# Alignment loops: the elementwise operation ahead of the lane shuffle, both ways

## The chip, the cores and the metric

One core of one Trainium2 chip. The metric is the device time of one execution of the whole program in microseconds; the kernel before takes 709.8 us (median of 3 runs, 707.68 to 717.93).

## What is computed

The reference is one decoder layer on x of shape (4, 1024, 256): a gated recurrence, then an alignment of a short context (4, 154, 256) with x by dynamic time warping, then a product in the frequency domain, each with a residual and a layer norm. The change lies in the alignment. Cut to what matters, for one of the four examples:

```
D = pairwise_euclidean(small, large)            # 154 x 1024
def col_step(left, inp):                        # forward: cumulated cost R
    d_ij, up, diag = inp
    r = d_ij + min(min(up, left), diag)
    return r, r
def step(carry, _):                             # backward: the cheapest path
    cd, cu, cl = R[i-1, j-1], R[i-1, j], R[i, j-1]
    choice = argmin([cd, cu, cl])               # diagonal, up or left
    ...
expanded = zeros((1024, 256)).at[j_idx].add(small[i_idx] * valid)
x = layernorm(x + expanded)
```

## The kernel before

The program is a sequence of blocks on one core, each written out by hand for every engine with semaphores between them: the recurrence, the projection and the distances, the alignment, and the output block, which adds the aligned context, takes the norms and writes the result.

In the alignment block the 154 rows of each example are treated as two halves of 77, one from the top and one from the bottom, and the 1024 columns are cut into 16 strips of LC = 64. Four examples, two halves and 16 strips make the 128 partitions ("lanes"). Strips are skewed: in step k lane w works at row k - w of its half, so 77 + 15 = STEPS = 92 steps take all lanes through. What crosses a strip's edge is one number per lane, and is moved to the neighbouring lane by a `stream_shuffle` of one column. This instruction appears in the profile as two, LOAD_MASK_SELECT and STREAM_SHUFFLE.

The forward step k, all on VectorE:

- wait for the scan before (s_row);
- shuffle (L1668): the last column of R[k] of each lane becomes the start value R[k+1, 0] of the next lane, from which the scan starts (s_edge);
- minimum (L1669): M = min(up, diagonal), 64 columns (s_min);
- in 12 of the steps (CHOOSE_AT), one of two comparisons over a whole chunk of steps (L1658, L1661), which TensorE later turns into flags of the path;
- scan (L1677): R[k+1] = min(M, left) + D along the 64 columns and one more. It stands behind its waits in this order:

```
if k in SKEW_AT:
    dve.wait_ge(s_d, SKEW_AT[k] + 1)     # k = 0, 2, 8, 16, ..., 88: ScalarE's copy of Dk
dve.wait_ge(s_min, k + 1)
if k >= 1:
    dve.wait_ge(s_edge, k)
```

After the last scan one more minimum (L1680) and a last pair of comparisons follow (L1658, L1661), then a short chain (L1685 to L1703) that finds where the halves meet.

The backward step k, from 92 down to 0, again on VectorE: wait for s_in, then s_back, then, in the first steps (k from 77), for ScalarE's flags F (s_f); scan (L1717) that walks the path through a row, S[k]; wait for it (s_path); shuffle (L1721) of its last column into S[k-1, 0] of the neighbouring lane (s_back); compare (L1722) that makes E[k-1], the places at which the row above may be entered (s_in). TensorE turns each four rows back (L1486, L1487), ScalarE copies them out (L1626, L1629) and places them (L1390). Behind both loops stands the output block (L1777 to L1868).

Of the kernel before, what the change touches and what calls it, by code (L numbers as in the profile page):

```python
# [5 lines left out]
ALU = mybir.AluOpType  # L6
# [942 lines left out]
LC = T // W  # L949
# [17 lines left out]
def view(t, off, *dims):  # L967

    return bass.AP(tensor=t.tensor, offset=t.offset + off, ap=[list(t.ap[0])] + [list(d) for d in dims])
# [321 lines left out]
def alignment_block(nc, dram, HG, Zd, PTa, PTb, Mf, turn, cst):  # L1291
# [9 lines left out]
    with ExitStack() as ctx:  # L1301
# [3 lines left out]
        def sem(name):  # L1305
            return ctx.enter_context(nc.semaphore(name))
# [3 lines left out]
        RW, DW = LC + 2, LC + 1  # L1310
        RING = 2 * CHUNK
# [4 lines left out]
        R = HGf[:, Rof:Rof + (STEPS + 1) * RW].rearrange("p (k j) -> p k j", j=RW)  # L1316
        M = HGf[:, Mof:Mof + RING * DW].rearrange("p (k j) -> p k j", j=DW)
# [3 lines left out]
        TW = LC + 2  # L1321
# [4 lines left out]
        S = Zb[:, 0:(TOP + 1) * TW].rearrange("p (k m) -> p k m", m=TW)  # L1326
# [25 lines left out]
        s_init, pe_d, s_d, s_min, s_row, s_edge, s_ch = (sem("c_" + k) for k in ("init", "pe_d", "d", "min", "row", "edge", "ch"))  # L1352
        s_pick, pe_f, s_f, pe_g, s_meet, pe_i = (sem("c_" + k) for k in ("pick", "pe_f", "f", "pe_g", "meet", "pe_i"))
        s_path, s_in, s_back, s_pre, s_tail = (sem("c_" + k) for k in ("path", "in", "back", "pre", "tail"))
# [42 lines left out]
        def place_lower(eng, g, i):  # L1397

            home, at = outer_bank(eng, g, i), LC * (W - 2 - QUAD * g - 2 * i)
            return pair_place(eng, PTa[HP:P, :, at:at + 2 * LC], home[HP:P, :])  # L1400

        @block.sync
        def _(sp):
            for i, k in enumerate(("cos", "sin", "msin")):
                sp.dma_start(trg[i][:, :, :], dram[k].rearrange("(k p) n -> p k n", p=P)).then_inc(ld_f, 16)
            for i, k in enumerate(("w_re", "w_im")):
                sp.dma_start(wri[:, i], dram[k].rearrange("(k p) n -> p k n", p=P)).then_inc(ld_f, 16)
# [232 lines left out]
        @block.vector  # L1640
        def _(dve):
            inits = [(R[:, 0, :], BIG), (R[:, 1, 0:1], BIG), (M[:, :, LC:DW], BIG)]
            for a, v in inits:
                dve.memset(a, v).then_inc(s_init, 1)
            dve.tensor_scalar(Dk[:, :, LC:DW], view(wave[:, :], LAST, (0, STEPS), (1, 1)), BIG, None, ALU.mult).then_inc(s_init, 1)
            dve.wait_ge(s_init, 1)
            dve.tensor_scalar(R[:, 0, 0:1], wave[:, FIRST:FIRST + 1], -BIG, BIG, ALU.mult, ALU.add).then_inc(s_init, 1)
            dve.wait_ge(s_init, 5)

            def choose(c, part):  # L1650

                k0, k1 = CHUNKS[c]
                r, n = k0 % RING, k1 - k0
                if part == 0:
                    if c >= 2:
                        dve.wait_ge(pe_f, 1 + max(g for g in range(len(GROUPS)) if CHUNK_OF[g] <= c - 2))
                    out = view(stay[:, :, :], LC * r + LC - 1, (LC, n), (-1, LC))
                    dve.tensor_tensor(out, M[:, r:r + n, 0:LC], R[:, k0 + 1:k1 + 1, 0:LC], ALU.is_le).then_inc(s_ch, 1)  # L1658
                else:
                    out = view(up[:, :, :], LC * r + LC - 1, (LC, n), (-1, LC))  # L1660
                    dve.tensor_tensor(out, R[:, k0:k1, 0:LC], R[:, k0:k1, 1:DW], ALU.is_gt).then_inc(s_ch, 1)  # L1661

            shift = [W - 1] + list(range(W - 1)) + [L - 1] + list(range(W, L - 1))
            for k in range(STEPS):
                if k >= 1:
                    dve.wait_ge(s_row, k)
                if k >= 1:
                    dve.stream_shuffle(R[:, k + 1, 0:1], R[:, k, DW:RW], shift).then_inc(s_edge, 1)  # L1668
                dve.tensor_tensor(M[:, k % RING, 0:LC], R[:, k, 1:DW], R[:, k, 0:LC], ALU.min).then_inc(s_min, 1)  # L1669
                if k in CHOOSE_AT:  # L1670
                    choose(*CHOOSE_AT[k])
                if k in SKEW_AT:
                    dve.wait_ge(s_d, SKEW_AT[k] + 1)
# [3 lines that stand above are left out]
                dve.tensor_tensor_scan(R[:, k + 1, 1:RW], M[:, k % RING, :], Dk[:, k, :], R[:, k + 1, 0:1],  # L1677
                                       ALU.min, ALU.add).then_inc(s_row, 1)
            dve.wait_ge(s_row, STEPS)
            dve.tensor_tensor(M[:, STEPS % RING, 0:LC], R[:, STEPS, 1:DW], R[:, STEPS, 0:LC], ALU.min).then_inc(s_min, 1)  # L1680
            for part in range(2):
                choose(len(CHUNKS) - 1, part)

            dve.wait_ge(pe_g, 1)
            dve.tensor_reduce(least[:, 0:1], total, AX.X, ALU.min).then_inc(s_meet, 1)  # L1685
            dve.wait_ge(s_meet, 1)
            dve.tensor_copy(sq[:, 0, :], least[:, 0:1].broadcast_to([P, L])).then_inc(s_meet, 1)
            dve.wait_ge(s_meet, 2)
            dve.transpose(sq[:, 1, :], sq[:, 0, :]).then_inc(s_meet, 1)
            dve.wait_ge(s_meet, 3)  # L1690
            dve.tensor_reduce(least[:, 1:2], sq[:, 1, :], AX.X, ALU.min).then_inc(s_meet, 1)
            dve.wait_ge(s_meet, 4)
            dve.scalar_tensor_tensor(key[:, :], total, least[:, 1:2], wave[:, KEY:KEY + LC], ALU.is_le, ALU.mult).then_inc(s_meet, 1)
            dve.wait_ge(s_meet, 5)
            dve.tensor_reduce(least[:, 2:3], key[:, :], AX.X, ALU.max).then_inc(s_meet, 1)
            dve.wait_ge(s_meet, 6)
            dve.tensor_scalar(sq[:, 2, :], wave[:, SAME:SAME + L], least[:, 2:3], None, ALU.mult).then_inc(s_meet, 1)
            dve.wait_ge(s_meet, 7)
            dve.transpose(sq[:, 3, :], sq[:, 2, :]).then_inc(s_meet, 1)
            dve.wait_ge(s_meet, 8)  # L1700
            dve.tensor_reduce(least[:, 3:4], sq[:, 3, :], AX.X, ALU.max).then_inc(s_meet, 1)
            dve.wait_ge(s_meet, 9)
            dve.tensor_scalar(cross[:, :], view(key[:, :], LC - 1, (-1, LC)), least[:, 3:4], 8.0, ALU.is_equal, ALU.mult).then_inc(s_meet, 1)  # L1703

            dve.wait_ge(s_pre, 3)
            dve.wait_ge(s_fill, 1)
            shift = list(range(1, W)) + [0] + list(range(W + 1, L)) + [W]
            for k in reversed(range(TOP + 1)):
                n = TOP - k
                if n >= 1:  # L1710
                    dve.wait_ge(s_in, n)
                    dve.wait_ge(s_back, n)
                if k in (EARLY - 1, 8 * 8 + 7):
                    dve.wait_ge(s_f, 8 + W + (1 if k == EARLY - 1 else 2))
                if k >= EARLY:
                    dve.wait_ge(s_f, 8 + n + 1)
                dve.tensor_tensor_scan(S[:, k, 1:TW], F[:, k, 0:LC + 1], E[:, k, 0:LC + 1], S[:, k, 0:1],  # L1717
                                       ALU.add, ALU.mult).then_inc(s_path, 1)
                if k >= 1:
                    dve.wait_ge(s_path, n + 1)  # L1720
                    dve.stream_shuffle(S[:, k - 1, 0:1], S[:, k, LC + 1:TW], shift).then_inc(s_back, 1)  # L1721
                    dve.scalar_tensor_tensor(E[:, k - 1, 0:LC], S[:, k, 0:LC], 0.0, S[:, k, 1:LC + 1],  # L1722
                                             ALU.is_equal, ALU.is_lt).then_inc(s_in, 1)

            for i in (1, 0):
                place_lower(dve, 0, i).then_inc(s_pd, 1)
            dve.wait_ge(s_pd, 2)
# [247 lines left out]
```

## Time and profile before

| | |
|---|---|
| median of 3 runs | 709.8 us (707.68 to 717.93) |
| the profiled execution | 708.78 us |
| its span, first to last instruction | 706.7 us |
| VectorE busy | 567.0 us (80% of the span) |
| TensorE busy | 581.9 us (82%) |
| ScalarE busy | 342.6 us (48%) |
| GpSimd busy | 14.4 us (2%) |
| mean granted TensorE clock | 0.89 |

The rows come from the profiled execution; starts count from the first instruction. In them DVE is VectorE, ACT ScalarE, PE TensorE, POOL GpSimd. HG holds R, M and Dk of the forward loop; Zd holds S and E of the backward loop. A number in brackets behind a row is the idle time in front of it and what ended it. A wait for a result of the same engine shows only as a gap between two rows. Busy shares are averages over the whole program, whose blocks have different limits.

### The profile page before, as it was taken

How to read it: one execution, taken by the hardware profiler on the slowest of the kernel's cores; microseconds unless marked ns; L12 is line 12 of the kernel's file. 1: busy time of each engine (PE TensorE's matmuls, PEld its weight loads, DVE VectorE, ACT ScalarE, POOL GpSimd, SP SyncE). 2: the span in 40 equal slices, each digit the busy share in tenths (PEclk: the TensorE clock that was granted, in tenths of full speed). 3: DMA queues.
4: the chain of work that ended last, by engine and by line, in shares of the span. 5: the costliest groups of instructions: out<-in, count | busy, mean ns of one | idle time of the engine just before them, and what ended most of it. 6: DMA issues, size and time to landing. Idle time of an engine off the chain costs nothing. (4 is left out here: it accounts for less than half of the span.)

```text
span 706.7 us, 23844 instructions
## 1 busy us (share of the span) xinstructions
PE 581.9 (82%) x10043; PEld 355.9 (50%) x10048; DVE 567.0 (80%) x1781; ACT 342.6 (48%) x768; POOL 14.4 (2%) x26
## 2 busy tenths in 40 slices
PE   5899999998899989999878299898778544657996
PEld 2344444443444444444466177676676332545884
DVE  4047797997979888898988579866989888886995
ACT  1376554645445563654511154454124241756897
POOL 0000000000000000000000140000001000000000
PEclk9999999999999999999999699998558555556999
DMA  9001010100101002000100250002000000000113
GB/s 307 2 1 31 2 31 4 31 3 3 31 3 31 3 3 67 2 31 4 61 3 1 62 139 3 2 3 68 15 5 1 1 2 4 3 4 1 59 62 120
DMA packets 22480, 21.34 MB, mean 30 GB/s; under 512 B 1066, under 2 KB 20837, under 8 KB 22373
## 3 DMA queue, kind: packets, MB, share of 16 engines
q1 hardware_dynamic: 22373, 19.77, 9.1%
q8 instruction: 84, 1.38, 0.8%
q14 instruction: 23, 0.19, 0.1%
HBM read 15.58 MB, written 4.19 MB: 28 GB/s over the span
## 5 line engine op out<-in xcount | busy, mean ns | idle before, releaser
L176 PE MATMUL bank<-x_all 128*128 128x512 f32 x512 | 252.8, 619 | 15.7 <-DMA x_all<-in_x_t 7.6
L176 PEld LDWEIGHTS bank<-x_all 128*128 128x128 f32 x512 | 88.9, 192 | 93.3 <-issue 77.8
L1112 PE MATMUL b_bank<-wout,HG 128*128 128x256 f32 x176 | 45.5, 403 | 13.1 <-PEq L736 12.5
L1112 PEld LDWEIGHTS b_bank<-wout,HG 128*128 128x128 f32 x176 | 33.0, 198 | 19.3 <-issue 12.6
L521 DVE TENSOR_TENSOR_SCAN S<-keep,lam 128x528 f32<-128x528 f32 x32 | 39.9, 1255 | 2.0 <-DVE St L590 1.2
L631 DVE TENSOR_TENSOR_SCAN H<-lam,E 128x528 f32<-128x528 f32 x32 | 40.2, 1258 | 1.1
L1486 PE MATMUL c_bank<-unit,Zd 32*32 32x32 bf16 x616 | 20.8, 193 | 23.6 <-DVE Zd L1717 19.6
L1439 PE MATMUL c_bank<-tri,Zd 32*32 32x32 f32 x1472 | 29.5, 253 | 10.7 <-issue 9.0
L364 ACT ACTIVATE lam<-bank,bias 128x512 f32<-128x512 f32 x32 | 20.1, 693 | 36.8 <-DVE H L631 32.6
L1717 DVE TENSOR_TENSOR_SCAN Zd<-F,Zd 128x65 bf16<-128x65 bf16 x93 | 32.8, 353 | 4.4 <-ACT F L1582 0.8
L1677 DVE TENSOR_TENSOR_SCAN HG<-HG 128x65 f32<-128x65 f32 x92 | 32.6, 354 | 4.5 <-ACT HG L1593 1.1
L359 ACT ACTIVATE HG<-bank 128x512 f32 (+1 forms) x32 | 18.7, 594 | 33.2 <-PE bank L176 33.2
L1439 PEld LDWEIGHTS c_bank<-tri,Zd 32*32 32x32 f32 x1472 | 28.1, 175 | 12.8 <-issue 12.8
L1796 PE MATMUL d_bank<-Mf,x2T 128*128 128x256 f32 x128 | 32.8, 378 | 0.0
L206 PEld LDWEIGHTS bank<-idle 128*32 128x32 bf16 x64 | 5.9, 92 | 50.2 <-ACT Ym L374 23.3
L369 ACT ACTIVATE V<-bank,bias 128x512 f32<-128x512 f32 x32 | 20.8, 677 | 20.0 <-PE bank L176 20.0
L1181 ACT ACTIVATE sd<-mv,eps 128x1 f32<-128x1 f32 x22 | 6.5, 294 | 47.1 <-DVE mv L1252 47.1
L1486 PEld LDWEIGHTS c_bank<-unit,Zd 32*32 32x32 bf16 x616 | 13.3, 98 | 31.6 <-DVE Zd L1717 24.3
L1145 PE MATMUL b_bank<-ctxT,x1T 128*32 128x77 f32 x1024 | 23.1, 232 | 6.6 <-DVE Zd L1283 6.6
L388 ACT ACT_TABLE_LOAD x22 | 28.2, 1283 | 0.4
L374 ACT ACTIVATE Ym<-bank 128x128 f32<-128x128 f32 x32 | 8.9, 277 | 36.5 <-PE bank L215 36.4
L597 DVE TENSOR_TENSOR gm<-bank,tri 128x128 f32<-128x128 f32 x32 | 9.3, 292 | 19.6 <-PE bank L224 19.6
(253 smaller groups left out, 1248.2 us busy)
## 6 DMA issues: line engine op xcount, KB each, us to landing
x_all<-in_x_t SPq DMA_DIRECT2D x16, 256.0 KB, 3.0
x_all<-in_x_tok SPq DMA_DIRECT2D x8, 512.0 KB, 5.4
out_y<-x_all SPq DMA_DIRECT2D x8, 512.0 KB, 2.9
HG<-in_wlv_t SPq DMA_DIRECT2D x1, 2048.0 KB, 11.1
x_all<-in_win_t SPq DMA_DIRECT2D x1, 1024.0 KB, 4.9
ctxT<-in_ctx_t SPq DMA_DIRECT2D x1, 616.0 KB, 5.4
HG<-in_win SPq DMA_DIRECT2D x1, 512.0 KB, 6.3
wout<-in_wout_t SPq DMA_DIRECT2D x1, 512.0 KB, 7.4
```

Of the source, the lines that this page charges most:

```text
L176: return te.matmul(PJ[c][:, :], lhs, xT[:, par, k, :, :], start=(k == 0), stop=(k == KD - 1))
L369: act.activation(seg(V[par], c), bank_view(c), ACT.Identity, bias=bias[:, 1, c:c + 1]).then_inc(ev["v"], 1)
L388: act.activation(tab[:, i:i + 1], cst["eps"][:, 0:1], function)
L521: dve.tensor_tensor_scan(flat(S, n), keep[:, :, :].rearrange("p s l -> p (s l)"), flat(lam[par], n), 0.0, ALU.mult, ALU.add).then_inc(s_sc ...
L631: dve.tensor_tensor_scan(h1[:, :, :].rearrange("p s l -> p (s l)"), flat(lam[par], n), E[:, :, :].rearrange("p s l -> p (s l)"), 0.0, ALU. ...
L1112: last = te.matmul(PO[n % 2][:, 0:D], token_tile(HG[:, c], i), wout[:, c, :], start=(c == 0), stop=(c == CT - 1))
L1145: last = te.matmul(PD[jb % 2][L * b:L * b + L, HR * h:HR * h + HR], own, half_rows(ctxT[:, k, b, :], h), start=(k == 0), stop=(k == KD - 1))
L1439: last = te.matmul(turned[i % 2][q, at:at + CW], src, cst["tri"][q, 0, :], start=True, stop=True)
L1486: te.matmul(out, E[q, k, m], plus, start=True, stop=False)
L1677: dve.tensor_tensor_scan(R[:, k + 1, 1:RW], M[:, k % RING, :], Dk[:, k, :], R[:, k + 1, 0:1], ALU.min, ALU.add).then_inc(s_row, 1)
L1717: dve.tensor_tensor_scan(S[:, k, 1:TW], F[:, k, 0:LC + 1], E[:, k, 0:LC + 1], S[:, k, 0:1], ALU.add, ALU.mult).then_inc(s_path, 1)
L1796: last = te.matmul(PF[j % 4][:, 0:D], x2T[:, j % 4, k, :], Mf[:, k, :], start=False, stop=(k == KD - 1))
```

## The change

In both loops two neighbouring statements change places. Forward, the minimum is issued first and the shuffle second, both behind the same wait for the scan before; backward, the compare is issued first and the shuffle second. Operands, semaphores and their counts, and the waits in front of the scans stay as they are.

```diff
@@ forward
                 if k >= 1:
                     dve.wait_ge(s_row, k)
+                dve.tensor_tensor(M[:, k % RING, 0:LC], R[:, k, 1:DW], R[:, k, 0:LC], ALU.min).then_inc(s_min, 1)
                 if k >= 1:
                     dve.stream_shuffle(R[:, k + 1, 0:1], R[:, k, DW:RW], shift).then_inc(s_edge, 1)
-                dve.tensor_tensor(M[:, k % RING, 0:LC], R[:, k, 1:DW], R[:, k, 0:LC], ALU.min).then_inc(s_min, 1)
                 if k in CHOOSE_AT:
                     choose(*CHOOSE_AT[k])
@@ backward
                 if k >= 1:
                     dve.wait_ge(s_path, n + 1)
-                    dve.stream_shuffle(S[:, k - 1, 0:1], S[:, k, LC + 1:TW], shift).then_inc(s_back, 1)
                     dve.scalar_tensor_tensor(E[:, k - 1, 0:LC], S[:, k, 0:LC], 0.0, S[:, k, 1:LC + 1],
                                              ALU.is_equal, ALU.is_lt).then_inc(s_in, 1)
+                    dve.stream_shuffle(S[:, k - 1, 0:1], S[:, k, LC + 1:TW], shift).then_inc(s_back, 1)
```

## Rows read from the trace of the kernel before

**Rows 1.** The page: TensorE's clock in 40 slices; the last chain by line.

```profile
PEclk9999999999999999999999699998558555556999
...
DVE d_st L1830 3%; DVE x_all L1856 1%; PE d_bank L1796 1%; DVE d_nm L1843 1%; ACT d_sd L1804 1%; DVE d_rs L1838 1%; DVE d_mv L1834 0%; ACT x_all L1808 0%; PE d_bank L1793 0%; PE d_bank L1777 0%; PE d_bank L1787 0%; ACTq L1732 0%; ACT x2T L1821 0%; PE d_bank L1779 0%
```

**Rows 2.** Table by stretches (start:end, length, busy time of each engine, clock).

```profile
490.90:569.50 78.60, 56.11 (x1738) 45.85 (x1736) 70.64 (x380) 19.10 (x42) 3.07 (x5) 0.63 0.06 20
572.70:639.20 66.50, 36.41 (x1567) 26.39 (x1568) 58.74 (x369) 35.51 (x96) 0.00 (x0) 0.50 0.01 3
```

**Rows 3.** View of waits, VectorE, 490 to 640 us: total, times, longest.

```profile
DVE HG L1677 <- ACT HG L1593: 1.1, 2, 0.6
```

**Rows 4.** Timeline of VectorE, forward loop: start, length, instruction.

```profile
501.39 0.35 DVE L1677 TENSOR_TENSOR_SCAN HG<-HG 128x65 f32<-128x65 f32 x1
501.78 0.01 DVE L1668 LOAD_MASK_SELECT HG<-HG  x1
501.78 0.15 DVE L1668 STREAM_SHUFFLE HG<-HG 128x1 f32<-128x1 f32 x1
501.85 0.22 DVE L1669 TENSOR_TENSOR HG<-HG 128x64 f32<-128x64 f32 x1
502.10 0.35 DVE L1677 TENSOR_TENSOR_SCAN HG<-HG 128x65 f32<-128x65 f32 x1
...
502.56 0.22 DVE L1669 TENSOR_TENSOR HG<-HG 128x64 f32<-128x64 f32 x1
502.87 0.35 DVE L1677 TENSOR_TENSOR_SCAN HG<-HG 128x65 f32<-128x65 f32 x1
...
503.33 0.21 DVE L1669 TENSOR_TENSOR HG<-HG 128x64 f32<-128x64 f32 x1
503.46 1.22 DVE L1658 TENSOR_TENSOR stay<-HG 128x1024 bf16<-128x1024 f32 x1
504.60 0.35 DVE L1677 TENSOR_TENSOR_SCAN HG<-HG 128x65 f32<-128x65 f32 x1
```

**Rows 5.** Groups of VectorE by line, forward loop: busy us, mean ns, idle.

```profile
L1669 DVE TENSOR_TENSOR HG<-HG 128x64 f32<-128x64 f32 x91 | 19.7, 217 | 0.0
L1668 DVE STREAM_SHUFFLE HG<-HG 128x1 f32<-128x1 f32 x91 | 13.8, 152 | 0.0
```

**Rows 6.** The same for the backward loop.

```profile
L1717 DVE TENSOR_TENSOR_SCAN Zd<-F,Zd 128x65 bf16<-128x65 bf16 x93 | 32.8, 353 | 4.4 <-ACT F L1582 0.8 <-DVE Zd L1722 0.3
```

**Rows 7.** Timeline of VectorE, backward loop: scans near both ends.

```profile
573.61 0.35 DVE L1717 TENSOR_TENSOR_SCAN Zd<-F,Zd 128x65 bf16<-128x65 bf16 x1
...
574.32 0.35 DVE L1717 TENSOR_TENSOR_SCAN Zd<-F,Zd 128x65 bf16<-128x65 bf16 x1
...
636.60 0.35 DVE L1717 TENSOR_TENSOR_SCAN Zd<-F,Zd 128x65 bf16<-128x65 bf16 x1
...
637.31 0.35 DVE L1717 TENSOR_TENSOR_SCAN Zd<-F,Zd 128x65 bf16<-128x65 bf16 x1
```

**Rows 8.** Timeline of VectorE, behind the last forward scan.

```profile
568.10 0.35 DVE L1677 TENSOR_TENSOR_SCAN HG<-HG 128x65 f32<-128x65 f32 x1
568.49 0.23 DVE L1680 TENSOR_TENSOR HG<-HG 128x64 f32<-128x64 f32 x1
568.63 0.42 DVE L1658 TENSOR_TENSOR stay<-HG 128x256 bf16<-128x256 f32 x1
```

**Rows 9.** Timeline of ScalarE, end of the backward loop.

```profile
633.83 0.28 ACT L1626 ACTIVATE HG<-c_bank 128x128 bf16<-128x128 f32 x1 [2.31 <-PE c_bank L1487]
...
637.22 2.44 ACT L1390 ACTIVATE PTa<-c_bank 64x512 bf16<-64x512 f32 x4
639.68 0.28 ACT L1626 ACTIVATE HG<-c_bank 128x128 bf16<-128x128 f32 x1
```

**Rows 10.** Independent transposes: timeline, then the line's own view (min/median/max ns).

```profile
373.50 1.30 DVE L607 STREAM_TRANSPOSE Sd<-Tm 32x128 f32<-32x128 f32 x4
...
L607 DVE STREAM_TRANSPOSE Sd<-Tm x32: 298/302/307, 82.6 to 374.5; 32x128 f32<-32x128 f32 x32
```

## The prediction, made before the changed kernel was run

> **What bounds the kernel now.** I read the page first: the granted clock in slices of 17.7 us, and the chain [rows 1]. The two loops that the change edits lie from 491 to 569 us (forward) and from 573 to 639 us (backward). The table by stretches gives each engine's busy time there [rows 2]: VectorE is busy for 70.6 of 78.6 us and for 58.7 of 66.5 us, and TensorE, at half clock in the second stretch, for no more than 56 and 36 us. The view of waits says what VectorE's few pauses were for: over both loops it waited for ScalarE at the forward scan twice, 1.1 us in all [rows 3]. What is left of its idle time is the gap between an instruction and the next one that needs its result. So both loops are one dependent chain on VectorE, and a change of the length of one step goes to the end of the kernel unless something else is late. The chain of work that ended last names only lines of the output stage behind these loops [rows 1], which starts when they are done; it says nothing of their inside.
>
> The step itself is read from the timeline of VectorE [rows 4]. A plain forward step is: scan, gap, mask load and shuffle (one column), elementwise minimum (64 columns), gap, scan. The scan at 501.39 is followed by the shuffle at 501.78, by the minimum at 501.85 and by the next scan at 502.10: 0.71 us. The reader is to see that the minimum starts 0.07 us behind a shuffle that lasts 0.152 us [rows 5]: the two don't wait for each other, and overlap. The next scan needs both. The minimum, 0.217 us long, ends at 502.07, and the scan starts 0.03 to 0.04 us later; the shuffle had ended at 501.93, 0.13 us before. The backward step is as long: from the scan at 573.61 to that at 637.31 there are 89 steps in 63.70 us [rows 7], which is 0.716, or 0.713 without the one pause of 0.3 us that VectorE has in this loop [rows 6].
>
> **The change part by part.** No instruction is added or removed. Order only: minimum (or, backward, the compare that makes E) first, mask load and shuffle second. The new step is priced link by link.
>
> 1. Scan to minimum. The first instruction behind the scan is now the elementwise one. After the last forward scan this order already exists: scan at 568.10, minimum at 568.49 [rows 8]. 0.39 us, the same as from a scan to its shuffle today.
>
> 2. Minimum to shuffle. An independent instruction behind a 64-column minimum starts 0.13 to 0.14 us after it: the choice at 503.46 behind the minimum at 503.33 [rows 4], and at 568.63 behind 568.49 [rows 8]. Today's other order costs 0.066, since the instruction in front is one column long. The mask load adds between nothing and its own 0.01 us. I take 0.137.
>
> 3. The shuffle itself, 0.152 us [rows 5]. It now ends last: 0.137 + 0.152 = 0.289 us behind the start of the minimum, which is through after 0.217.
>
> 4. Shuffle's end to scan. This is the dear link, and it is not the 0.03 us that the minimum's end has today. The scan stands behind two waits in the code, first for the minimum (L1674), then for the shuffle (L1676); backward, first for E, then for the shuffle. Today the wait that ends last is the first of them. What it costs when a later one ends last is shown by the steps of SKEW_AT, where a wait for ScalarE's copy of Dk comes first, and the minimum's is second. In such a step the minimum starts at 502.56, ends at 502.777, and the scan starts at 502.87, 0.09 us later, and the step is 0.77 us long and not 0.71 [rows 4]. There are eleven such steps (k = 8, 16 to 88), all with that length, and ScalarE was not late in them: it was waited for twice only, in steps 0 and 2 [rows 3]. Nor is it the number of waits: the first fifteen backward steps have three as well, but with E's wait first, and they are as short as the last ones with two [rows 7]. So I read it thus: the first wait is carried by the scan itself, and the others stand ahead of it in the engine's queue as a step of their own; when one of those is last, the scan is only taken up afterwards. The change leaves the waits in their order, so the shuffle's is a later one in all steps. I take 0.09.
>
> Sum: 0.39 + 0.137 + 0.152 + 0.09 = 0.769 us a step against 0.713, +0.056. Bounds of the main case, where the starts are read to 0.01 us: 0.385 and 0.13 for links 1 and 2 give 0.757 (+0.044); 0.15 for link 2 and 0.10 for link 4 give 0.792 (+0.079).
>
> **Which steps pay.** Forward, 91 steps have a shuffle. Twelve of them issue a choice behind the minimum, 1.2 us long (0.7 in the last two): it starts 0.39 + 0.137 + 0.07 = 0.597 us after the scan, and today 0.59 (502.87 to 503.46), and the next scan starts 1.14 us behind it [rows 4]; the shuffle is long done. Cost nothing; without that cover they would pay 0.056 each like the rest. Eleven are the SKEW_AT steps, which pay link 4 today already: 0.77 becomes 0.769. One is k = 2, where the wait for ScalarE (0.6 us at most [rows 3]) hides it. That leaves 67. Backward, all 92. So 159 x 0.056 = 8.9 us.
>
> What other engines see: TensorE waits for the minimum in the gather and for the scan in the backward loop; both follow VectorE. The minimum ends 0.07 us sooner relative to its scan, which the gather can't use, as its last product needs the last minimum (L1680), which the change leaves where it is. Only VectorE waits for the shuffle. DMA queues, SP and POOL are not passed. At the very end ScalarE is late by a little: its copies of 637.22 last 2.44 us, and its next one starts at 639.68, right at their end [rows 9], where the rhythm of four steps (twice 2.85 us after 633.83) would have had it at 639.53. A slower VectorE gives that back: -0.15 us. Total +8.7 us.
>
> The profiled execution took 708.78 us at a span of 706.7; with +8.7 it is 717.5. The median shown is 709.8, 1.0 above it. I stay with 717.5.
>
> **Rivals.**
>
> A. No change. If the step costs the sum of its instructions' slots and the last gap is alike whichever result is late, then 0.07 + 0.137 in one order is 0.137 + 0.07 in the other, and the time stays at 708.8. For it: the slots do add up like that in the steps with a choice. Against it: the last gap was not alike in the SKEW_AT steps, 0.09 for 0.035 [rows 4], and the tail of the last instruction (0.152 behind its start) counts where its slot (0.07) does not. The Trainium skill, "VectorE: DVE Perf Modes", section "The DRAIN you can't avoid", speaks for A: the next operation waits until the pipe is empty, a semaphore between two costs nothing extra, and one should cut the count of operations, not of semaphores. By it, too, the order is free; today's overlap of shuffle and minimum (0.07 against a length of 0.152 [rows 4, 5]) speaks against its first half. Chance 0.09.
>
> B. Not slower but slightly faster. The wait that ends last is the one carried by the scan after all, as if the waits' places followed the order of the work. Then link 4 is 0.035, today's gap: with links 1 and 2 at their lower ends the step is 0.385 + 0.13 + 0.152 + 0.035 = 0.702, a gain of 0.011 x 159 = 1.7 us: 707.0. With my middle values it is 0.714, no change; it turns into a gain once link 4 is under 0.034 us. Against it: the diff touches no wait. Chance 0.04.
>
> C. The shuffle doesn't overlap the minimum. Today the mask load always comes behind a finished scan, so that no row shows one behind a running instruction. Four independent transposes, which also move data between lanes, last 1.30 us together, at 0.302 each [rows 10]: one each 0.333 us, so none of them starts before the one ahead has ended. If the shuffle or its mask load is held in that way, link 2 is 0.217 + 0.031 = 0.248, the step is 0.39 + 0.248 + 0.152 + 0.09 = 0.88, +0.167, and 159 of them give 26.6 us: 735.3. If the mask load takes a slot of its own on the engine, as long as the shuffle's (0.07), the step is 0.769 + 0.07 = 0.839, +0.126, 20.0 us: 728.8. Against holding: those transposes each write another group of 32 partitions than the one ahead, while minimum and shuffle both work on all 128. The Trainium skill, same page, section "Two Vector instructions with no wait between them", holds an instruction only where the group in which it starts changes; by that rule the transposes are held and the shuffle is not, which is the main case. Chance 0.14, both variants.
>
> **How the numbers follow.** Main case 0.72, A 0.09, B 0.04, C 0.14, anything else 0.01. The likeliest gives 717.5; its own range is 715.6 (+0.044 a step, 7.0 us, less 0.15) to 721.3 (+0.079, 12.6 us). The range that holds 8 in 10 takes in A and B below and leaves out C: 707 to 723, the last 1.7 for the scatter of whole runs (the median lies 1.0 above the profiled time). About 2% (14 us) is what a measurement of this kernel can tell from no change. Main case and A and B are within it; C is beyond it; so slower by over 2% 0.15, faster by over 2% 0.01, the rest within.
>
> **What would show it.** In the changed kernel's timeline a plain step reads: scan, minimum 0.39 later, mask load and shuffle 0.14 behind it, scan 0.24 behind the shuffle's start (0.19 under B). The spacing of the backward scans is 0.77 (0.71 under A, 0.84 or 0.88 under C). The SKEW_AT steps are as long as plain ones. The choice steps keep 1.73. VectorE's busy time in each loop stays as it is, so the cost appears as idle time. The stretch from the first forward scan to the last grows by 3.8 us, the backward one by 5.2 us, all else by nothing. The forecast is wrong if the shuffle starts later than 0.16 us behind the minimum (C), or if the scan follows it within 0.05 us of its end (B); and the total is wrong if the output stage, which begins at half clock and gets the full one in its first slices [rows 1], gets it at another distance from its start.

## The result, and the profile after

The changed kernel takes 727.51 us (median of 4 runs, 723.83 to 731.32), the kernel before 713.87 us (median of 4, 707.68 to 721.74). The ratio is 1.021, with a 95% interval of 1.016 to 1.026: slower beyond the noise, though the interval does not settle whether by more than 2%. The forecast was 717.5 us in a range of 707 to 723.

The page of the changed kernel: span and granted clock, which answer to [rows 1].

```profile
span 725.8 us, 23844 instructions
PEclk9999999998999999999999599996567555556999
```

The span is 19.1 us longer. First, where. The starts of the first and last scan of each loop bound the stretches; first the kernel before, then the one after.

```profile
490.80 0.35 DVE L1677 TENSOR_TENSOR_SCAN HG<-HG 128x65 f32<-128x65 f32 x1 [0.55 <-ACT HG L1593]
...
572.89 0.35 DVE L1717 TENSOR_TENSOR_SCAN Zd<-F,Zd 128x65 bf16<-128x65 bf16 x1 [0.84 <-ACT F L1582]
...
638.74 0.35 DVE L1717 TENSOR_TENSOR_SCAN Zd<-F,Zd 128x65 bf16<-128x65 bf16 x1
```

```profile
496.70 0.35 DVE L1677 TENSOR_TENSOR_SCAN HG<-HG 128x65 f32<-128x65 f32 x1 [0.53 <-ACT HG L1593]
...
579.92 0.35 DVE L1677 TENSOR_TENSOR_SCAN HG<-HG 128x65 f32<-128x65 f32 x1
...
584.70 0.35 DVE L1717 TENSOR_TENSOR_SCAN Zd<-F,Zd 128x65 bf16<-128x65 bf16 x1 [0.84 <-ACT F L1582]
...
657.80 0.35 DVE L1717 TENSOR_TENSOR_SCAN Zd<-F,Zd 128x65 bf16<-128x65 bf16 x1
```

With the last forward scan of before at 568.10 [rows 8], the forward loop took 77.3 us and takes 83.2, the backward one 65.8 and 73.1: +5.9 and +7.3, together 13.2 us. Between the loops 4.8 us lie in both, and from the last scan to the end 67.9 to 68.0 us in both. The other 5.9 us are there before the first scan (496.70 against 490.80), in a part that the change doesn't touch. The table of that stretch (length, busy time of TensorE, weight loads, VectorE, ScalarE and GpSimd, clock), before and after:

```profile
0.00:490.80 490.80, 430.28 (x6343) 236.48 (x6346) 384.21 (x796) 234.87 (x494) 11.28 (x21) 0.98 0.11 31
```

```profile
0.00:496.70 496.70, 434.67 (x6342) 239.22 (x6345) 384.41 (x797) 235.09 (x494) 11.29 (x21) 0.97 0.11 31
```

TensorE's granted clock was 0.98 there, and is 0.97: full speed but for some short spells at half, which in the clock records of the two traces add up to 18.1 and 31.0 us. TensorE's busy time grew by 4.4 us, VectorE's by 0.2. The experiments below come back to it.

The table by stretches for the two loops, as [rows 2], and the wait for ScalarE, as [rows 3]:

```profile
496.80:581.30 84.50, 56.27 (x1738) 45.76 (x1737) 72.28 (x380) 19.12 (x42) 1.59 (x5) 0.62 0.06 18
584.50:658.30 73.80, 37.36 (x1573) 26.44 (x1574) 60.58 (x369) 36.06 (x96) 0.00 (x0) 0.50 0.01 3
```

```profile
DVE HG L1677 <- ACT HG L1593: 1.0, 2, 0.5
```

VectorE is the bound as before; in the loops no wait for another engine has come in. Now the steps. Timeline of VectorE in the forward loop, as [rows 4]: a plain step, and the next one, a SKEW_AT step that ends with the scan at 503.49; then a step with a choice.

```profile
502.26 0.23 DVE L1667 TENSOR_TENSOR HG<-HG 128x64 f32<-128x64 f32 x1
502.41 0.01 DVE L1669 LOAD_MASK_SELECT HG<-HG  x1
502.41 0.15 DVE L1669 STREAM_SHUFFLE HG<-HG 128x1 f32<-128x1 f32 x1
502.66 0.35 DVE L1677 TENSOR_TENSOR_SCAN HG<-HG 128x65 f32<-128x65 f32 x1
503.05 0.23 DVE L1667 TENSOR_TENSOR HG<-HG 128x64 f32<-128x64 f32 x1
...
503.49 0.35 DVE L1677 TENSOR_TENSOR_SCAN HG<-HG 128x65 f32<-128x65 f32 x1
```

```profile
509.87 0.35 DVE L1677 TENSOR_TENSOR_SCAN HG<-HG 128x65 f32<-128x65 f32 x1
...
510.47 1.22 DVE L1658 TENSOR_TENSOR stay<-HG 128x1024 bf16<-128x1024 f32 x1
511.60 0.35 DVE L1677 TENSOR_TENSOR_SCAN HG<-HG 128x65 f32<-128x65 f32 x1
```

The groups by line, as [rows 5]:

```profile
L1677 DVE TENSOR_TENSOR_SCAN HG<-HG 128x65 f32<-128x65 f32 x92 | 32.4, 352 | 9.5 <-ACT HG L1593 1.0
L1667 DVE TENSOR_TENSOR HG<-HG 128x64 f32<-128x64 f32 x91 | 20.6, 227 | 3.1
```

The new step reads: minimum 502.26, shuffle 502.41 (0.15 later), scan 502.66 (0.25 behind the shuffle's start, 0.10 behind its end), next minimum 503.05, 0.39 on. The median of the 67 plain steps is 0.793 us, against 0.713 before; single ones lie between 0.785 and 0.797, but for one of 0.933. In that one (551.33 to 552.26) GpSimd is at work until 552.00, and the scan ahead of it, 0.41, and the minimum, 0.31, are themselves longer; the kernel before has such a step too. The minimum is now 0.226 us long in the records and not 0.217, as L1680's 0.23 was before [rows 8]; both are the first instruction behind the wait for a scan. The SKEW_AT step, from 502.66 to 503.49, takes 0.83 (0.82 over all eleven), where it took 0.77. A choice step is 1.73 as before.

Scans of the backward loop near both ends, as [rows 7]:

```profile
585.48 0.35 DVE L1717 TENSOR_TENSOR_SCAN Zd<-F,Zd 128x65 bf16<-128x65 bf16 x1
...
586.26 0.35 DVE L1717 TENSOR_TENSOR_SCAN Zd<-F,Zd 128x65 bf16<-128x65 bf16 x1
...
656.22 0.35 DVE L1717 TENSOR_TENSOR_SCAN Zd<-F,Zd 128x65 bf16<-128x65 bf16 x1
...
657.01 0.35 DVE L1717 TENSOR_TENSOR_SCAN Zd<-F,Zd 128x65 bf16<-128x65 bf16 x1
```

The step is 0.78 us in the first sixteen and at k = 71, which have a third wait (for ScalarE's flags), and 0.793 in the others; before it was 0.713 in all of them, but for the one pause.

### The profile page after: what moved, and what is told of

Its sections match the earlier page's. It is cut to its first block and busy times, and to the rows that moved or that the text cites. A ratio compares the mean times of both kernels' runs of the same rounds, so it can differ in the third digit from the quotient of the medians.

```text
span 725.8 us, 23844 instructions
## 1 busy us (share of the span) xinstructions
PE 587.8 (81%) x10043; PEld 358.8 (49%) x10048; DVE 570.7 (79%) x1781; ACT 343.2 (47%) x768; POOL 12.9 (2%) x26
## 5 line engine op out<-in xcount | busy, mean ns | idle before, releaser
L1717 DVE TENSOR_TENSOR_SCAN Zd<-F,Zd 128x65 bf16<-128x65 bf16 x93 | 32.8, 352 | 10.5 <-ACT F L1582 0.8
L1439 PE MATMUL c_bank<-tri,Zd 32*32 32x32 f32 x1472 | 29.5, 252 | 11.2 <-issue 9.5
L1439 PEld LDWEIGHTS c_bank<-tri,Zd 32*32 32x32 f32 x1472 | 28.1, 175 | 13.4 <-issue 13.4
L625 DVE TENSOR_TENSOR E<-V,bank 128x512 f32<-128x512 f32 x32 | 21.8, 680 | 7.2 <-PE bank L240 6.9
```

Of the source, the lines that this page charges most:

```text
L625: dve.tensor_tensor(E[:, :, 1:L1].rearrange("p (c b) l -> p c b l", c=CT), V[par][:, s0:s0 + CB, :].rearrange("p (c b) l -> p c b l", c=CT ...
L1439: last = te.matmul(turned[i % 2][q, at:at + CW], src, cst["tri"][q, 0, :], start=True, stop=True)
```

## The experiments

All edits stand against the kernel that each section names. "Loop" is the time from the first to the last scan of a loop.

### The waits exchanged in the changed kernel (after_edge_first)

```diff
-                dve.wait_ge(s_min, k + 1)
                 if k >= 1:
                     dve.wait_ge(s_edge, k)
+                dve.wait_ge(s_min, k + 1)
...
-                    dve.wait_ge(s_in, n)
                     dve.wait_ge(s_back, n)
+                    dve.wait_ge(s_in, n)
```

> The changed kernel, but ahead of each scan the wait for the shuffle is named first and the wait for the minimum (backward: for E) second. Theory W (a wait that is named first is carried by the scan and costs about 0.035 us behind the end of the work, a later one about 0.10): the shuffle's link falls from 0.10 to about 0.035, a plain step from 0.793 to about 0.727 us, the backward loop from 73.1 to about 67.0 us, the forward one from 83.2 to about 79 us (the SKEW_AT steps stay at 0.82). Rival S (the price is of the order on the engine: the shuffle is held back by the operation ahead, and the scan reads its start value late): the step stays at 0.79 and the loops at 83.2 and 73.1 us.

Measured: 715.41 us against 713.34, ratio 1.003 (1.000 to 1.007); loops 78.5 and 67.0 us. VectorE in the forward loop, the last scan being that of a SKEW_AT step:

```profile
504.81 0.35 DVE L1677 TENSOR_TENSOR_SCAN HG<-HG 128x65 f32<-128x65 f32 x1
505.20 0.23 DVE L1667 TENSOR_TENSOR HG<-HG 128x64 f32<-128x64 f32 x1
505.35 0.15 DVE L1669 STREAM_SHUFFLE HG<-HG 128x1 f32<-128x1 f32 x1
505.53 0.35 DVE L1677 TENSOR_TENSOR_SCAN HG<-HG 128x65 f32<-128x65 f32 x1
...
506.31 0.35 DVE L1677 TENSOR_TENSOR_SCAN HG<-HG 128x65 f32<-128x65 f32 x1
```

From the minimum at 505.20 to the shuffle it is 0.15 us as before this edit, but the scan starts 0.035 behind the shuffle's end (505.50) and not 0.10. The step is 0.725. Nothing changed its place but two waits, and 11 of the 13.2 us are gone. One detail was expected wrongly: the SKEW_AT steps fell to 0.78 and did not stay at 0.82 (nine of the eleven; those of k = 8 and 64 were longer, that of k = 8 by a wait for ScalarE); the shuffle's wait is now the second of their three, no longer the last.

### The waits exchanged in the kernel before (before_edge_first)

The same exchange, in the kernel before.

> The kernel before, with the shuffle ahead of the elementwise operation, but with the two waits ahead of each scan exchanged, the shuffle's first. Theory W: now the elementwise operation, which ends last, is the one with the later wait; its link rises from 0.035 to about 0.10, a plain step from 0.713 to 0.78 us, the backward loop from 65.8 to about 72 us and the forward one from 77.3 to about 82 us, though nothing changes its place on the engine. Rival S: all stays, 0.713, 65.8 and 77.3 us.

Measured: 725.51 us against 713.34, ratio 1.018 (1.011 to 1.026); loops 84.4 and 72.0 us, 2.2 us of the forward one a longer wait for ScalarE in step 2. ScalarE in its turn waited for TensorE's products (L1439), 3.7 us and not the 1.5 of before; why TensorE was late with them is open.

```profile
504.87 0.35 DVE L1677 TENSOR_TENSOR_SCAN HG<-HG 128x65 f32<-128x65 f32 x1
505.26 0.15 DVE L1668 STREAM_SHUFFLE HG<-HG 128x1 f32<-128x1 f32 x1
505.33 0.21 DVE L1669 TENSOR_TENSOR HG<-HG 128x64 f32<-128x64 f32 x1
505.65 0.35 DVE L1677 TENSOR_TENSOR_SCAN HG<-HG 128x65 f32<-128x65 f32 x1
```

The minimum ends at 505.54, and the scan starts at 505.65, 0.11 us later, where it was 0.03 to 0.04. The step is 0.781 with the operations in their old order. So most of the loss of the change (11 of 13.2 us in the loops, that longer wait left out) can be had without the change.

### Each half alone (fwd_only, bwd_only)

The kernel before with the forward, or the backward pair alone exchanged.

> Only the forward half of the change. If the two loops are independent chains: forward loop 83.2 us as in the changed kernel, backward loop 65.8 us as before, the rest alike but for the recurrence, which the change doesn't touch and which may start the loops anywhere between 490.8 and 496.7 us. If part of the time had come through TensorE's clock or through ScalarE's lateness at the end, the backward loop or the output stage would move too.

> Only the backward half of the change. Independent chains: forward loop 77.3 us, backward loop 73.1 us, output stage as before. Its first scans, k from 91 to 77, come at 0.78 us and the rest at 0.793, as in the changed kernel.

Measured: 715.11 us with loops 83.3 and 65.8 us, and 717.04 us with loops 77.3 and 73.1 us. Each is a single run. The groups of the scans (busy us, mean ns, then idle time ahead of them) read with the forward half alone as in the changed kernel above (forward, 9.5 us idle) and as in [rows 6] (backward, 4.4). With the backward half alone they are:

```profile
L1717 DVE TENSOR_TENSOR_SCAN Zd<-F,Zd 128x65 bf16<-128x65 bf16 x93 | 32.8, 353 | 10.5 <-ACT F L1582 0.8 <-DVE Zd L1723 0.5
L1677 DVE TENSOR_TENSOR_SCAN HG<-HG 128x65 f32<-128x65 f32 x92 | 32.5, 354 | 4.5 <-ACT HG L1593 1.1
```

The idle time ahead of a scan stands at 9.5 to 10.5 us in the exchanged loop and at 4.4 to 4.5 in the other: two independent chains, whose costs add up.

### One semaphore for both (after_one_sem)

```diff
-                    dve.stream_shuffle(R[:, k + 1, 0:1], R[:, k, DW:RW], shift).then_inc(s_edge, 1)
+                    dve.stream_shuffle(R[:, k + 1, 0:1], R[:, k, DW:RW], shift).then_inc(s_min, 1)
...
-                dve.wait_ge(s_min, k + 1)
-                if k >= 1:
-                    dve.wait_ge(s_edge, k)
+                dve.wait_ge(s_min, 2 * k + 1)
```

and likewise backward (both count s_in); TensorE's gather waits for the doubled count.

> The changed kernel, but elementwise operation and shuffle count up the same semaphore, and the scan waits for it once, for the sum. Theory W (only a wait carried by the scan itself is cheap): a plain step as with the shuffle's wait first, 0.725 us, the backward loop 67.0 us; in the SKEW_AT steps the joint wait is the second and stands alone, 0.79 us against 0.82. Forward loop about 78.4 us. Rival S2 (exchanging the two waits helped because the scan's start value is then known to be ready before M): the step stays near 0.79.

Measured: 717.27 us against 714.54, ratio 1.004 (1.000 to 1.008); backward loop 66.9 us, forward 80.8 us, again with a longer wait (2.3 us) in step 2. Forward steps, the scan at 507.17 being that of a SKEW_AT step:

```profile
505.65 0.35 DVE L1675 TENSOR_TENSOR_SCAN HG<-HG 128x65 f32<-128x65 f32 x1
...
506.37 0.35 DVE L1675 TENSOR_TENSOR_SCAN HG<-HG 128x65 f32<-128x65 f32 x1
...
507.17 0.35 DVE L1675 TENSOR_TENSOR_SCAN HG<-HG 128x65 f32<-128x65 f32 x1
```

0.725 us as with the waits exchanged, and 0.794 in the SKEW_AT step, where the joint wait is named second. Both results now count in one semaphore, and the price still follows the place. So it isn't which of the two results is known first, but where the wait stands.

### A wait more (after_extra_wait)

```diff
                 dve.wait_ge(s_min, k + 1)
+                if k >= 1 and k not in SKEW_AT:
+                    dve.wait_ge(s_init, 5)
                 if k >= 1:
                     dve.wait_ge(s_edge, k)
...
                     dve.wait_ge(s_back, n)
+                    if k < EARLY - 1 and k != 8 * 8 + 7:
+                        dve.wait_ge(s_pre, 3)
```

> The changed kernel with one more wait, for something long since done, ahead of each scan: forward between the waits for the minimum and the shuffle, backward (from k = 75 down, but for k = 71) behind the shuffle's. Two later waits seem to share one step in the queue, and their order in it to matter: the first fifteen backward steps, which name ScalarE's flags last, take 0.78 us and not 0.793, and the SKEW_AT steps 0.82. If so: forward plain steps rise from 0.793 to 0.82, backward ones fall from 0.793 to 0.78 us though a wait was added; forward loop 83.2 + 67 x 0.028 = 85.1, backward 73.1 - 75 x 0.013 = 72.1 us. If the place in the pair doesn't matter, both stay or both rise.

Measured: 720.41 us (one run); loops 85.2 and 72.1 us. Three forward scans, then two backward ones:

```profile
498.50 0.35 DVE L1679 TENSOR_TENSOR_SCAN HG<-HG 128x65 f32<-128x65 f32 x1
...
499.32 0.35 DVE L1679 TENSOR_TENSOR_SCAN HG<-HG 128x65 f32<-128x65 f32 x1
...
648.04 0.35 DVE L1721 TENSOR_TENSOR_SCAN Zd<-F,Zd 128x65 bf16<-128x65 bf16 x1
...
648.82 0.35 DVE L1721 TENSOR_TENSOR_SCAN Zd<-F,Zd 128x65 bf16<-128x65 bf16 x1
```

0.82 forward and 0.78 backward, as expected: one more wait made one loop slower and the other faster. With two later waits, the one named last of all costs most, the one in the middle least.

### Half a minimum, and a copy for the shuffle (after_half_min, after_copy)

Forward minimum over 32 columns (`M[:, k % RING, 0:LC // 2]`), which leaves half of each row's minimum out; and `tensor_copy` of the same column in place of `stream_shuffle`, both ways, which leaves out the move to the neighbouring lane.

> The changed kernel with the forward minimum over 32 of its 64 columns (the right half of M stays at a large number, so R is not the reference's). If the shuffle follows the minimum as soon as its columns are issued: minimum to shuffle falls from 0.15 by 32 columns, about 0.033 us, and the plain forward step from 0.793 to 0.760 us, the forward loop by 78 x 0.033 = 2.6 to about 80.6 us; backward nothing. If the mask load waits a fixed time, the step stays at 0.793.

> The changed kernel with a plain copy of the one column within its lane in place of mask load and shuffle, both ways (so what should come from the neighbouring lane comes from its own, and the alignment is not the reference's). If the mask load takes about 0.01 us behind the minimum: the second operation starts 0.14 us behind it and not 0.15, and the step is 0.78 us; if the mask load costs nothing, 0.793; if a shuffle is held back in a way that a copy isn't, 0.73 or less.

Measured, one run each: 720.14 us, loops 79.8 and 73.1 us; and 718.63 us, loops 82.2 and 71.8 us. First the half minimum, then the copy:

```profile
505.21 0.19 DVE L1667 TENSOR_TENSOR HG<-HG 128x32 f32<-128x32 f32 x1
505.32 0.15 DVE L1669 STREAM_SHUFFLE HG<-HG 128x1 f32<-128x1 f32 x1
```

```profile
506.62 0.23 DVE L1667 TENSOR_TENSOR HG<-HG 128x64 f32<-128x64 f32 x1
506.76 0.15 DVE L1669 COPY HG<-HG 128x1 f32<-128x1 f32 x1
507.01 0.35 DVE L1677 TENSOR_TENSOR_SCAN HG<-HG 128x65 f32<-128x65 f32 x1
```

With half the columns the shuffle follows after 0.118 us and not 0.151 (medians), and the plain step is 0.760: the link got shorter with the columns, 0.033 us for 32. The forward loop fell by 3.4 us, not 2.6: the twelve choice steps gained 0.033 each as well, since the choice, too, starts sooner behind the shorter minimum, and step 2 waited 0.4 us less for ScalarE. With a copy the second operation starts 0.143 behind the minimum, 0.008 sooner than the shuffle: that is the mask load. The step is 0.780 forward and 0.783 backward, since the copy is also shorter than the shuffle, 0.146 and 0.149 us against 0.151. A shuffle is not held back beyond its mask load.

### The best of the versions (before_min_first)

In the kernel before, in SKEW_AT steps the minimum's wait ahead of ScalarE's.

```diff
+                dve.wait_ge(s_min, k + 1)
                 if k in SKEW_AT:
                     dve.wait_ge(s_d, SKEW_AT[k] + 1)
-                dve.wait_ge(s_min, k + 1)
```

> The kernel before, with one thing changed: in the SKEW_AT steps the wait for the minimum is named ahead of the wait for ScalarE's Dk (met long before, except in steps 0 and 2). Theory W: these eleven steps fall from 0.768 to 0.713 us, all others stay; the forward loop goes from 77.3 to 76.7 us, the backward one stays at 65.8 us, the whole at -0.6 us, which the timed runs can't show. If the 0.055 us were the price of reading what ScalarE wrote, or of a third wait, the steps stay at 0.768.

Measured: 711.68 us against 714.50, ratio 0.996 (0.993 to 1.000). Ten of the eleven SKEW_AT steps fell to 0.713 us; that of k = 8 took 0.895, as ScalarE's copy was late in it. The loops are 76.9 and 65.8 us: the forward one 0.4 us shorter, 10 x 0.055 less what k = 8 lost. The timed runs lean the same way, but what they show beyond that is scatter. Its loops are the shortest here.

### The changed kernel once more (after_again)

> The changed kernel once more. If the 5.9 us by which its forward loop started later in the first trace (496.7 against 490.8 us) are chance, the recurrence ahead of it not being touched: the loops are again 83.2 and 73.1 us, the start lies anywhere among those seen in the other kernels (488.3 to 498.5 us), and the ratio to before comes down from 1.021 towards 1 + 13.2/713 = 1.0185. If the order of the instructions had also slowed what lies ahead (code lies elsewhere, another alignment), the start stays near 496.7 us and the ratio near 1.027.

Measured: 726.09 us (median of 6) against 710.75, ratio 1.022 (1.018 to 1.026); loops 83.2 and 73.0 us, first scan at 495.8 us. The loops repeat to 0.1 us. The start is again late, and lies inside what the other kernels showed (488.3 to 498.5). Of the six other kernels with the minimum first in the forward loop four started at 488.3 to 492.6 us and two at 493.7 and 498.5; the four with the shuffle first started at 490.8 to 492.8. That speaks against a part of the change in the late start, and does not exclude one. The start goes with the time that TensorE spent at half clock ahead of it: 17.1 to 34.1 us over the twelve traces, 31.0 and 30.7 in the two of the changed kernel; the three traces with most of it are the three that started last. The loops alone give 13.2 / 713 = 1.0185, which the interval just holds. Over all chips and runs, the ten of the changed kernel have their median at 726.6 us and the 54 of the kernel before at 713.9, 12.7 us apart. Whether 1 or 2 us more belong to the change is not settled, but no mechanism for it is seen.

## Why the prediction was right or wrong

All step lengths in one table, in us, by which result ends last and where its wait is named ahead of the scan:

| the wait that ends last is named | shuffle first on the engine, operation ends last | operation first, shuffle ends last |
|---|---|---|
| first | 0.713 (before) | 0.725 (waits exchanged; one semaphore) |
| second of two | 0.781 (before, waits exchanged) | 0.793 (after) |
| second of three | 0.768 (before, SKEW_AT) | 0.780 (after, first sixteen backward; one wait more, backward) |
| last of three | 0.810 (before exchanged, SKEW_AT) | 0.822 (after, SKEW_AT; one wait more) |

Rows and columns add up: the order on the engine costs 0.012 us a step, the place of the wait 0.068, 0.055 or 0.097. The change's +0.080 in a plain step is 0.012 and 0.068.

How the queue makes this price, the traces show too. In the timeline a wait on the same engine is only a gap, but the view of a single line has a row for a wait that stands in the engine's queue (DVEq) as a record of its own, an EVENT_SEMAPHORE. Count, then shortest, median and longest ns, then first and last start:

```profile
L1674 DVEq EVENT_SEMAPHORE  x1: 21/21/21, 490.3 to 490.3; - x1
L1676 DVEq EVENT_SEMAPHORE  x91: 21/21/139, 491.4 to 568.0; - x91
```

```profile
L1676 DVEq EVENT_SEMAPHORE  x91: 21/21/50, 497.4 to 579.9; - x91
```

```profile
L1674 DVEq EVENT_SEMAPHORE  x13: 21/21/21, 498.0 to 576.1; - x13
```

```profile
L1678 DVEq EVENT_SEMAPHORE  x91: 49/50/50, 489.0 to 573.4; - x91
```

These are the kernel before, the changed one, one semaphore for both, and one wait more. Before, the minimum's wait (L1674) has a record in step 0 alone, where it is named second; in the 91 others there is one record, at the line of the wait named last. With one semaphore and one wait the plain steps have no record at all, only the 13 that also wait for ScalarE. So the scan itself carries the wait named first, and the others stand ahead of it in one record, whether two or three are named. The kept trace names the semaphores in these records in just this way, with the one named last of three in front. Its times say what a result costs that ends last. Carried by the scan: the scan starts 0.035 us behind it. Alone in the record: the record ends 0.060 behind it, the scan starts 0.045 after that, together 0.104. In a record for two: 0.091 where the wait is the one named second, 0.133 where it is the one named last. The differences are the rows of the table. Why a record takes this long no run here shows.

- **What bounds the loops**: right. VectorE's chain, step by step; TensorE and ScalarE did not come in, and both halves add up.
- **Link 1**, 0.39 from scan to minimum: right.
- **Link 2**, minimum to shuffle: forecast 0.137, measured 0.151. The choice behind L1680 starts 0.14 after it [rows 8]; that, and not the 0.13 of [rows 4], was the row for a minimum that is first behind its wait, and the mask load's 0.008 comes on top. It lies at the upper bound (0.15).
- **Link 3**, the shuffle's 0.152: right.
- **Link 4**, shuffle's end to scan: forecast 0.09, measured 0.104. The mechanism was right: the first wait is carried by the scan, the others stand ahead of it as a step of their own, and the experiments show the price in both orders. But it was read from the SKEW_AT steps, where the wait is second of three. Second of two costs 0.013 more.
- **The sum a step**: this is the step that failed. 0.056 us was forecast, 0.080 measured, just beyond the upper bound that I had given (0.079): links 2 and 4 were too small by 0.014 each, and link 1 gave back 0.003. Of the 159 steps 142 paid 0.080, and the seventeen backward ones with a third wait 0.067, for which the forecast had no price of their own: together 12.5 us and not 8.9.
- **Which steps pay**: the choice steps hid it, and the 67 and 92 others paid. (One choice step of before had been 0.2 us longer than the rest, beside GpSimd's work, which after falls on a plain step.) "SKEW_AT steps cost nothing" was wrong: 0.768 became 0.822, since the shuffle's wait is the last of three where the minimum's was the middle one. 11 x 0.054 = 0.6 us.
- **The tail's -0.15 us**: wrong, if small. ScalarE is no longer late, its copy of the last rows starts 0.79 us behind the last scan (658.59, from 657.80) and not 0.94. But the placing behind it starts no sooner: 659.12 is 1.32 us behind the last scan, and so was 640.06 behind 638.74. It reads what TensorE's products make (L1514, L1517), and their first starts 0.64 us behind the last scan in both. ScalarE after, then before:

```profile
658.59 0.28 ACT L1626 ACTIVATE HG<-c_bank 128x128 bf16<-128x128 f32 x1 [0.20 <-PE c_bank L1487]
...
659.12 3.53 ACT L1390 ACTIVATE PTa<-c_bank 64x512 bf16<-64x512 f32 x6
```

```profile
640.06 3.05 ACT L1390 ACTIVATE PTa<-c_bank 64x512 bf16<-64x512 f32 x5
```

- **The total**: two terms were too small, by about as much. The loops grew by 13.2 us, where the sum had 8.7 in all. And the sum stood on the profiled run of before, 708.78, while that kernel's median is 713.87 as soon as a fourth run is in; over all its 54 runs here, on several chips, it lay between 706.6 and 721.7, with the median at 713.9. I had allowed 1.7 us for this scatter, from three runs 10 us apart. With the right loops on the old base the forecast would have been 722.0, with the right base and the old sum 722.6, both just inside the range; the two together make 727.1, and 727.5 was measured. So the mechanism held, and both the price of a step and the base that it was added to were mis-sized.
- **Rival A** (order and waits are free): fell with the exchange of waits alone, 0.068 us a step. The Trainium skill ("VectorE: DVE Perf Modes", "The DRAIN you can't avoid") says of a chain of copies, one semaphore behind each, that the semaphore costs nothing extra. The trace does not bear that out for a second wait: named first it leaves 0.035 us behind the end of the work, named second 0.104. What the first one costs against no wait at all, no run here shows.
- **Rival B** (the shuffle's wait costs 0.035): not what the change does, but what it becomes with the waits exchanged, 0.725. Even so it is no gain, for link 2 is 0.15.
- **Rival C** (the shuffle is held): fell. Its start lies 0.075 us ahead of the minimum's end, and half a minimum brought it forward by 0.033. With the mask load at 0.008, its other variant (a slot of 0.07) fell too.

## What to carry to other kernels

In a chain of short dependent instructions, name first the wait whose result comes last; here that was worth 0.07 us each time, more than the order of the instructions (0.012). An exchange of two instructions also changes which result is late, so the waits of the reader have to be looked at again with it. And where the order of the results can change, one semaphore that both producers count leaves a single wait, which here cost no more than the best order of two (0.725).

## What the hardware showed beyond that

One wait more made a loop faster: backward 73.1 to 72.1 us, with an already met wait named last of three. And the start of the loops lay between 488.3 and 498.5 us over the traces here, later where TensorE had more short spells at half clock in a part that no edit touches: 10 us of scatter in a program of 713 us; the loops themselves repeated to 0.1 us. A change of half a microsecond inside the loops is plain in the trace; by the whole runs it could not be told from scatter.
